# Another order of work in a gated cross-attention and mixture-of-experts kernel

### Which function is being tuned?

```python
def reference(x, ctx, mask, g_xattn, g_ffn, ...):           # x, ctx: (64, 64, 128) fp32
    q = _layernorm(x) @ Wq + bq                              # head dim 8
    k, v = ctx @ Wk + bk, ctx @ Wv + bv
    s = _layer_norm_scores(q @ k.T / sqrt(128))              # (s - mean) / (std + eps), ddof 1
    attn = softmax(s + where(mask, -1e-32, 0))
    x = x + tanh(g_xattn) * (tile(attn @ v, 16) @ Wout + bout)
    n = _layernorm(x)
    score = sigmoid(n @ router_w.T)                          # 64 experts, 8 groups
    # best 4 groups by the sum of their top 2, best 8 experts in them, weights normalised times 2.5
    routed = sum_e c[:, e] * (square(relu(n @ up_w[e])) @ down_w[e])
    shared = square(relu(n @ shared_up_w)) @ shared_down_w
    return x + tanh(g_ffn) * (routed + shared)
```

### What was edited?

TensorE makes wq's product ahead of the transposes of x, and the three bias products behind the product m2 and no longer behind the softmax; VectorE takes the two biases right after the variance of the scores. Of the casts of the up weights (eight pieces), VectorE keeps piece 0, ScalarE piece 1, ahead of rw_hi, and GpSimd's transfers take six pieces in place of four. The first subtraction of the up weights and rw_lo move from VectorE to GpSimd, the former ahead of its cast transfers. Both units of pair 0 start before the sums of squares. Ten up pairs in place of 13 precede the downs, and the other seven stand between them. The squares follow a list by relu. A few more warming products are spread over the attention.

```diff
--- before.py
+++ after.py
@@ -106,18 +106,17 @@
     return range(index_of(piece.start, chunks), index_of(piece.stop - 1, chunks) + 1)
 
 
-AHEAD = 13
-UP_AFTER = {1: 13, 2: 14, 3: 15, 4: 16}
+AHEAD = 10
+UPS_BEFORE = {1: (10,), 2: (11, 12), 3: (13,), 4: (14,), 5: (15,), 6: (16,)}
+SQUARES_BY = {2: 1, 5: 2, 8: 3, 9: 5, 10: 7, 12: 8, 13: 10, 14: 11, 15: 13, 16: NPAIR}
 ROUTED_WEIGHTS = 7
 SHARED_WEIGHTS = 2
-SQ_EARLY = 5
-SQ_LEAD = 6
 G_LEAD = 3
-WARM = [7, 0, 0, 0, 0, 0, 0]
-UP_HI_DVE = (0, 1)
-UP_HI_ACT = (2, 3)
-UP_LO_EARLY = 5
-UP_LO_REST = 6
+WARM = [6, 1, 1, 1, 2, 1]
+UP_HI_DVE = (0,)
+UP_HI_ACT = (1,)
+UP_LO_EARLY = 3
+UP_LO_REST = 5
 NG_T = 5
 OWN = 8
 SLOT_OF = [j % 3 for j in range(NPAIR)]
@@ -265,9 +264,9 @@
         kT_ps = bkA[:, 0:P]
         qT_ps = banks[:, 1, 0:P]
         m2_ps = o_ps[:, 0:2 * H]
-        bias_ps, bias_o_ps = banks[:, 3, 0:1], banks[:, 3, 1:2]
+        bias_ps, bias_o_ps = bkB[:, 0:1], bkB[:, 1:2]
         q_n = y_ps
-        sig_e, den = (banks[:, 0, c:c + NT] for c in (304, 308))
+        sig_e, den, neg_mean = (banks[:, 0, c:c + NT] for c in (304, 308, 312))
         p_ps = banks[:, 0:2, P:2 * P].rearrange("p i (t k) -> p i t k", k=SEQ)
         sc_ps = banks[:, 0:NT, 0:SEQ]
         vw_ps = [bank.rearrange("p (j c) -> p j c", c=2 * H) for bank in (o_ps, bkB)]
@@ -420,11 +419,15 @@
             pool.wait_ge(s_var, 1)
             pool.tensor_tensor(sigma[:], var_s[:], pos_half[:], ALU.pow).then_inc(s_sigma, 1)
 
+            up_low(pool, 0)
             for p in range(len(UP_PIECES)):
                 if p not in UP_HI_DVE and p not in UP_HI_ACT:
                     pool.dma_start(up_hi[:, UP_PIECES[p], :], up[:, UP_PIECES[p], :]).then_inc(s_hicast[p], 16)
 
-            for p in range(1, UP_LO_EARLY):
+            up_low(pool, 1)
+            pool.wait_ge(s_rwhi, 1)
+            pool.tensor_tensor(rw_lo[:], par("rwT"), rw_hi[:].bitcast(F32), ALU.subtract).then_inc(s_rwlo, 1)
+            for p in range(2, UP_LO_EARLY):
                 up_low(pool, p)
 
             pool.wait_ge(s_v2, 1)
@@ -481,6 +484,8 @@
             act.wait_ge(s_m2p, 1)
             act.wait_ge(s_tg, 1)
             act.activation(m2[:], m2_ps, ACT.Copy, scale=tg[:, 0:1]).then_inc(s_m2, 1)
+            for p in UP_HI_ACT:
+                up_high(act, act.copy, p)
             act.copy(rw_hi[:], par("rwT")).then_inc(s_rwhi, 1)
 
             for i in range(2):
@@ -496,8 +501,6 @@
             for i in range(2):
                 act.wait_ge(s_pTp, i + 1)
                 act.copy(pT[0:SEQ, i, 0, :], pT_ps[i][0:SEQ]).then_inc(s_pT0, 1)
-            for p in UP_HI_ACT:
-                up_high(act, act.copy, p)
 
             act.wait_ge(s_bias, 1)
             for i in range(2):
@@ -533,19 +536,12 @@
 
             act.wait_ge(s_logit, 1)
             act.activation(score[:], logit[:], ACT.Sigmoid).then_inc(s_score, 1)
-            relu(0)
             done = 0
-            for j in range(1, AHEAD):
+            for j in range(NPAIR):
                 relu(j)
-                if done < min(SQ_EARLY, (j + 1) // 2):
-                    square(done)
-                    done += 1
-            for k in range(NPAIR):
-                while done < min(NPAIR - len(UP_AFTER) + sum(v < k for v in UP_AFTER), k + SQ_LEAD + 1):
-                    square(done)
-                    done += 1
-                if k in UP_AFTER:
-                    relu(UP_AFTER[k])
+                for s in range(done, SQUARES_BY.get(j, done)):
+                    square(s)
+                done = SQUARES_BY.get(j, done)
 
 
         @block.vector
@@ -555,6 +551,9 @@
             dve.tensor_scalar(cmat[:, 0:H], ident[:], -1.0 / H, None, ALU.add).then_inc(s_cmat, 1)
             dve.tensor_copy(cmat[:, H:2 * H], ident[:]).then_inc(s_cmat, 1)
 
+            dve.wait_ge(s_wqcp, 1)
+            dve.tensor_copy(wq_c[:], wqc_ps).then_inc(s_wqc, 1)
+
             dve.wait_ge(l_x, 16)
             for t in range(NT):
                 dve.bn_stats(stats[:, t, :], x_s[:, t, :]).then_inc(s_stats, 1)
@@ -564,9 +563,6 @@
                 dve.bn_aggr(mv[:, t, :], stats[:, t, :]).then_inc(s_mv, 1)
             dve.wait_ge(s_mv, NT)
             dve.tensor_scalar(ve[:], mv[:, :, 1], LN_EPS, None, ALU.add).then_inc(s_ve, 1)
-
-            dve.wait_ge(s_wqcp, 1)
-            dve.tensor_copy(wq_c[:], wqc_ps).then_inc(s_wqc, 1)
 
             dve.wait_ge(s_yp, 1)
             dve.wait_ge(s_rstd1, 1)
@@ -591,6 +587,11 @@
             dve.wait_ge(s_scmv, NT)
             dve.tensor_scalar(var_s[:], sc_mv[:, :, 1], float(SEQ) / (SEQ - 1), 0.0, ALU.mult, ALU.max).then_inc(s_var, 1)
 
+            dve.tensor_scalar(neg_mean, sc_mv[:, :, 0], -1.0, None, ALU.mult).then_inc(s_negm, 1)
+            dve.wait_ge(s_biasp, 2)
+            dve.wait_ge(s_tg, 1)
+            dve.tensor_scalar(bias_c[:], bias_ps, tg[:, 0:1], None, ALU.mult).then_inc(s_bias, 1)
+            dve.tensor_scalar(bias_o[:], bias_o_ps, par("bout"), tg[:, 0:1], ALU.add, ALU.mult).then_inc(s_bias, 1)
             for p in UP_HI_DVE:
                 up_high(dve, dve.tensor_copy, p)
             dve.wait_ge(s_sigma, 1)
@@ -603,8 +604,8 @@
                 dve.scalar_tensor_tensor(out=z_s[:, t, :], in0=sc_ps[:, t, :], scalar=rz[:, t:t + 1],
                                          in1=mask_t[:, t, :], op0=ALU.mult, op1=ALU.add).then_inc(s_z, 1)
                 if t == 0:
-                    dve.scalar_tensor_tensor(out=shift[:], in0=sc_mv[:, :, 0], scalar=-1.0, in1=rz[:],
-                                             op0=ALU.mult, op1=ALU.mult).then_inc(s_shift, 1)
+                    dve.wait_ge(s_negm, 1)
+                    dve.tensor_tensor(shift[:], neg_mean, rz[:], ALU.mult).then_inc(s_shift, 1)
 
             for i in range(2):
                 two = slice(2 * i, 2 * i + 2)
@@ -618,13 +619,6 @@
             for i in range(2):
                 dve.wait_ge(s_pTp, i + 1)
                 dve.tensor_copy(pT[SEQ:P, i, 1, :], pT_ps[i][SEQ:P]).then_inc(s_pT1, 1)
-            dve.wait_ge(s_biasp, 2)
-            dve.wait_ge(s_tg, 1)
-            dve.tensor_scalar(bias_c[:], bias_ps, tg[:, 0:1], None, ALU.mult).then_inc(s_bias, 1)
-            dve.tensor_scalar(bias_o[:], bias_o_ps, par("bout"), tg[:, 0:1], ALU.add, ALU.mult).then_inc(s_bias, 1)
-            up_low(dve, 0)
-            dve.wait_ge(s_rwhi, 1)
-            dve.tensor_tensor(rw_lo[:], par("rwT"), rw_hi[:].bitcast(F32), ALU.subtract).then_inc(s_rwlo, 1)
 
             dve.wait_ge(s_bias, 1)
             for i in range(2):
@@ -782,17 +776,17 @@
 
             keep_warm(x2c_ps, WARM[0])
 
-            pe.wait_ge(s_ident, 1)
-            pe.wait_ge(l_x, 16)
-            for t in range(NT):
-                ins = pe.transpose(xT_ps[:, tile(t)], x_s[:, t, :], ident[:])
-            ins.then_inc(s_xTp, 1)
-
             pe.wait_ge(s_cmat, 2)
             pe.wait_ge(l_pa, 16)
             pe.matmul(wqc_ps, cmat[:, 0:H], par("wq"), start=True, stop=True).then_inc(s_wqcp, 1)
             pe.wait_ge(s_pad, 2)
             pe.matmul(kT_ps, bk_pad[:].rearrange("p t d -> p (t d)"), ones_row[:], start=True, stop=False)
+
+            pe.wait_ge(s_ident, 1)
+            pe.wait_ge(l_x, 16)
+            for t in range(NT):
+                ins = pe.transpose(xT_ps[:, tile(t)], x_s[:, t, :], ident[:])
+            ins.then_inc(s_xTp, 1)
             keep_warm(banks[:, 3, :], WARM[1])
 
             pe.wait_ge(s_wqc, 1)
@@ -805,10 +799,11 @@
             for t in range(NT):
                 ins = pe.matmul(kT_ps[t * DP:(t + 1) * DP], wk_pad[:], ctxT[:, tile(t)], start=False, stop=True)
             ins.then_inc(s_kTp, 1)
+            keep_warm(banks[:, 3, :], WARM[2])
 
             pe.wait_ge(s_q, 1)
             pe.transpose(qT_ps, q_pad[:].rearrange("p t d -> p (t d)"), ident[:]).then_inc(s_qTp, 1)
-            keep_warm(banks[:, 3, :], WARM[2])
+            keep_warm(banks[:, 3, :], WARM[3])
 
             pe.wait_ge(s_qT, 1)
             pe.wait_ge(s_kT, 1)
@@ -821,20 +816,21 @@
             pe.wait_ge(l_pb, 16)
             pe.wait_ge(s_wc, 1)
             pe.matmul(m2_ps, par("wvT"), wout_both, start=True, stop=True).then_inc(s_m2p, 1)
+            pe.matmul(bias_ps, wout_c, par("bv"), start=True, stop=False)
+            pe.matmul(bias_ps, cmat[:, 0:H], par("bout"), start=False, stop=True).then_inc(s_biasp, 1)
+            pe.matmul(bias_o_ps, par("wout"), par("bv"), start=True, stop=True).then_inc(s_biasp, 1)
             for i in range(2):
                 pe.matmul(x2h_ps[i], cmat[:, 0:H], xT[:, HALF[i]], start=True, stop=False)
             pe.wait_ge(s_m2, 1)
             pe.wait_ge(s_ctxv, 1)
             for i in range(2):
+                if i == 1:
+                    pe.wait_ge(s_bias, 2)
                 for b in range(2):
                     ins = pe.matmul(vw_ps[i][:, b, :], ctxT_v[:, i, b, :], m2[:], start=True, stop=True)
                 ins.then_inc(s_vwp, 1)
 
             pe.wait_ge(s_z, NT)
```

(21 more changed lines are left out.)

### What did one profiled run look like?

How to read it: one execution, slowest core, us unless ns; L and a number is a source line. 1 busy time by engine, 2 the same in 40 slices (tenths; PEclk the granted TensorE clock), 3 DMA queues, 4 the chain that set the end, 5 groups by cost and what they waited for, 6 DMA issues and landing times.

```text
span 80.7 us, 1043 instructions; the slowest of 8 cores (78.5 to 80.7 us)
## 1 busy us (share of the span) xinstructions
PE 71.6 (89%) x314; PEld 53.5 (66%) x314; DVE 59.9 (74%) x139; ACT 43.7 (54%) x60; POOL 41.0 (51%) x55
## 2 busy tenths in 40 slices
PE   6978899894999999999999999999998879879930
PEld 2265777692997888888887658888867548548420
DVE  2273568895207899986995299999999999998070
ACT  4246123886407297999898997786998000000000
POOL 6413099469871220394043548993396694870000
PEclk9998555999755699999999999999999999999999
DMA  0879899961799799700058707707774976950003
GB/s 9 242 178 216 272 315 328 344 147 34 198 393 242 227 372 424 287 0 0 0 191 319 272 10 260 260 0 256 268 260 154 361 264 229 345 205 0 0 0 130
DMA packets 5477, 16.17 MB, mean 200 GB/s; under 512 B 864, under 2 KB 1376, under 8 KB 5472
## 3 DMA queue, kind: packets, MB, share of 16 engines
q0 software_dynamic: 3024, 10.36, 37.1%
q1 hardware_dynamic: 2304, 5.49, 23.7%
q10 hardware_dynamic: 144, 0.26, 0.9%
HBM read 6.67 MB, written 0.26 MB: 86 GB/s over the span
## 4 chain that ended last, share of the span: by engine, by line
PE 53%; DVE 12%; POOL 11%; issue 10%; DMA 4%; POOLq 3%; ACT 2%; DVEq 0%; ACTq 0%
PE banks L884 11%; PE banks L878 10%; PE banks L879 10%; PE banks L897 6%; DMA x_s<-in_x_tok 4%; POOL g_hi L443 4%; POOL g_lo L458 4%; PE banks L913 3%; POOLq L142 3%; PE banks L906 3%; PE banks L907 3%; POOL sigma L421 2%; PE banks L930 1%; POOL rstd L417 1%; ACT ctxT_v L508 1%
## 5 line engine op out<-in xcount | busy, mean ns | idle before, releaser
L878 PE MATMUL banks<-x_hi,up_hi 128*128 128x512 f32 x34 | 15.2, 448 | 0.0
L884 PE MATMUL banks<-x_lo,up_hi 128*128 128x512 f32 x34 | 14.2, 423 | 0.0
L879 PE MATMUL banks<-x_hi,up_lo 128*128 128x512 f32 x34 | 14.0, 412 | 0.0
L356 POOL TENSOR_TENSOR up_lo<-up_raw,up_hi 128x512 fp32r<-128x512 f32 (+1 forms) x7 | 10.1, 1454 | 6.2 <-DVE vw L743 4.4
L528 ACT ACTIVATE own<-banks 128x1024 f32<-128x1024 f32 x10 | 10.0, 1029 | 3.6 <-PE banks L884 3.5
L655 DVE TENSOR_TENSOR own<-own,banks 128x1024 f32<-128x1024 f32 x8 | 9.7, 1216 | 2.5 <-ACT own L532 2.5
L906 PE MATMUL banks<-g_hi,dn_hi 128*128 128x512 f32 x28 | 11.0, 393 | 0.0
L907 PE MATMUL banks<-g_hi,dn_lo 128*128 128x512 f32 x28 | 11.0, 392 | 0.0
L913 PE MATMUL banks<-g_lo,dn_hi 128*128 128x512 f32 x26 | 9.0, 427 | 2.2 <-POOL g_lo L458 1.5
L532 ACT ACTIVATE own<-own 128x1024 f32<-128x1024 f32 x10 | 10.2, 1055 | 0.0
L443 POOL DMA_DIRECT2D g_hi<-own x7 | 3.9, 551 | 9.1 <-DVE own L655 9.1
(11 more groups left out here) (162 smaller groups left out, 132.8 us busy)
## 6 DMA issues: line engine op xcount, KB each, us to landing
g_hi<-own POOLq DMA_DIRECT2D x7, 512.0 KB, 3.1
g_hi<-up_raw POOLq DMA_DIRECT2D x4, 512.0 KB, 3.4
up_raw<-in_up SPq DMA_DIRECT2D x3, 512.0 KB, 8.4
g_hi<-dn_raw POOLq DMA_DIRECT2D x3, 512.0 KB, 3.3
dn_raw<-in_dn SPq DMA_DIRECT2D x2, 640.0 KB, 5.1
dn_hi<-dn_raw POOLq DMA_DIRECT2D x2, 640.0 KB, 7.6
up_hi<-in_up POOLq DMA_DIRECT2D x3, 256.0 KB, 4.9
up_raw<-in_up SPq DMA_DIRECT2D x1, 640.0 KB, 11.7
```

The costliest lines, as they stand in the source:

```text
L356: eng.tensor_tensor(up_lo[:, UP_PIECES[p], :], up_raw[:, UP_PIECES[p], :], up_hi[:, UP_PIECES[p], :].bitcast(F32), ALU.subtract).then_inc( ...
L878: pe.matmul(h, up_hi[:, i, :], x_hi[:], start=True, stop=False)
L879: pe.matmul(h, up_lo[:, i, :], x_hi[:], start=False, stop=False)
L884: ins = pe.matmul(h, up_hi[:, i, :], x_lo[:], start=False, stop=True)
```

### How long did it take before?

| what | value |
|---|---|
| median of 3 runs | 83.05 us (82.94 to 84.38) |
| the profiled execution's own time | 82.81 us |
| its span, slowest core (5) | 80.7 us |
| spans of the 8 cores | 78.5 to 80.7 us |
| PE / DVE / ACT / POOL busy | 89% / 74% / 54% / 51% |

### What happened to the run time?

The kernel now needs 5.9% more time.

| kernel | median, us | ratio to the kernel before, 95% interval |
|---|---|---|
| before | 83.69 (4 runs) | 1 |
| changed | 88.62 (4 runs, 87.36 to 90.06) | 1.059 (1.030 to 1.088) |

The account below looks back on a forecast made before the run. Two chains were taken to set the end: VectorE, nearly full after the logits, and TensorE beside it almost without pause. Gains of 2.5 + 1.5 = 4 us, some 0.5 us given back by TensorE, gave 79.6 us, between 77.9 and 81.4 us.

Parts of the forecast that it names:

- New small costs (warm products, later cast requests and down loads) I take to lie in slack: Across the kernel: warm products, later cast requests and later down loads were assumed to fit in slack; no time charged.
- The way to a slower end that the prediction did name: GpSimd's added work makes up pieces or rw_lo late: 83.2 us; slower by over 2% was given 0.03.
- Two of its signs: Signs of the slower end: the start wins nothing, and the squares only move the wait from VectorE to TensorE.
- Logits 2 to 3 us earlier: Start, up to the logits: work moved out and two up units ahead of the sums; 2.5 us in the sum.
- the forecast's 4: Sum on VectorE: 2.5 + 1.5 = 4 us, of which TensorE gives some 0.5 us back.
- 1.5 us had been forecast: Before the logits: squares of x expected some 1.5 us earlier, x_hi some 0.7 us earlier.
- I take 1.5 us off the two waits of 3.4 us: VectorE after the logits: waits of 0.93 us (routed weights' transposes) and 2.46 us (ScalarE square) shrink by 1.5 us.
- squares 3 and 4, which the prediction names: ScalarE's order after the logits: squares 3 and 4 now behind relu 9, the reason given for 1.5 us off VectorE's waits.

### Why was the prediction wrong?

Forecast were 79.6 us; measured were 88.62 us against 83.69 us before, a ratio of 1.059.

**The main cause is late down weights.** The weights of the down projection are loaded, rounded by a cast transfer that GpSimd requests, and subtracted from the unrounded ones on VectorE. Their loads wait for the last cast transfer of the up weights. The change made six such transfers of four and put a subtraction of GpSimd ahead of their requests, and on the core read here the loads went out at 26.57 us instead of 19.58 us. VectorE then idled 4.20 us for the first down cast, where it had not waited before. Two runs show it, in both directions: with the loads released by the first cast transfer instead of the last, and nothing else altered, the changed kernel took 84.92 us (1.018 of the kernel before, 1.005 to 1.031), some 4 of the lost 6 points, and no core waited for the down cast; and the new dealing of casts alone, put into the kernel before, made that one slower, 85.31 us (1.033, 1.012 to 1.054), with waits of up to 3.69 us for the same cast.

**The step that failed: "New small costs (warm products, later cast requests and down loads) I take to lie in slack".** The prediction put these costs at nothing, without following the wait from the last cast to the load, to the load's own cast, to VectorE's subtraction. Before, the first down cast was requested at 23.94 us and used at 34.65 us, 10.7 us later. A load 7.0 us later and a slower landing (6.3 us from the request of the loads to that of the cast, against 4.4 us) left 1.8 us of it, and the cast needed 7.1 us to land (32.84 to 39.95 us). The 7.0 us are not the dealing alone: 2.0 us of them are the late start of the stage ahead, below. The way to a slower end that the prediction did name, up pieces or rw_lo arriving late, did not happen: TensorE waited for neither on the core read. Two of its signs did, by other ways: the start won nothing, and a wait moved from VectorE to TensorE.

**Logits 2 to 3 us earlier: this term, 2.5 us of the forecast's 4, came to nothing.** That work would leave the way from attention to logits was right: it took 5.32 us in place of 8.17 us. But 1.1 us of these 2.85 us came from TensorE's granted clock, 1.00 in place of 0.50 while the products of the logits ran, and the squares followed the start of attention 0.96 us earlier where 1.5 us had been forecast. The gain was lost ahead of it: the eight small products of the centred wq with x took 1.85 us on all eight cores, in place of 1.03 to 1.06 us on seven of eight, and started later too, so that the variance of the scores came 2.0 us later. From variance to attention all eight cores took 6.7 to 8.1 us in place of 5.9 to 6.3 us: the bias products and more warming products had been put on TensorE ahead of the softmax's transposes, and VectorE waited for these. Over the eight cores the logits came at 24.1 to 25.5 us, not before the 22.3 to 24.2 us of the kernel before. The prediction put the warming products at nothing and never asked what six instead of seven at the start, and more behind, do to it. With seven in the changed kernel five cores started fast (1.03 us for the eight small products) and had their logits at 22.1 to 22.7 us, where seven of eight had them at 23.0 to 24.2 us before; the kernel still took 87.72 us, since the down weights were late all the same and its slowest core had started slowly.

**"I take 1.5 us off the two waits of 3.4 us": gained and given back.** Of the two waits in which VectorE idled behind the logits, that of 2.46 us for a square did go, though not for the reason given: squares 3 and 4, which the prediction names, stood no later in ScalarE's order before (behind relu 7 and relu 9, now both behind relu 9). The square waited for was the fifth, counted from 0, and that one did move, from behind relu 12 to behind relu 10. But GpSimd had used the wait for its first subtraction of the down weights (44.30 to 45.59 us). Without it VectorE's first low part, the subtraction that gives what rounding left of a result, meets two such subtractions of GpSimd, and takes 3.96 us in place of 1.22 us; TensorE waits 3.97 us behind it, and VectorE 2.37 us for the square that follows from that. With the casts dealt out as before in the changed kernel, and so no late weights, this low part still took 4.0 us on all eight cores (85.90 us); with the order of relus, squares and products of before put back instead, it took 1.22 to 1.33 us on the three cores with little wait for the down cast, which ended at 77.9 to 81.0 us, and 4.0 us on the other five, at 82.9 to 85.0 us (86.23 us). A long wait for the weights thus brings the long low part too, and the two costs do not simply add.

**What is settled and what is open.** With all three undone (loads released early, order of before, eight warming products) the kernel took 83.46 us, 1.010 (1.001 to 1.019) of the kernel before: these three account for nearly all of the loss. The six of its cores that started fast took 78.4 to 79.9 us, where seven cores took 80.0 to 80.7 us before and one 78.5 us; the two that started slowly, 81.6 and 80.8 us, set the time. What is left of the change is worth a microsecond at most there, and no run separates it from the early loads and from the higher granted clock around the logits. No run took the early bias products or the later warming products back alone, so their price is read only from the stage between variance and attention, and what raised the clock at the logits stays open. Why a core starts slowly in one run and not in another was not settled: one core of eight did in the kernel before, and five of eight in the same kernel with only its casts dealt out anew, which come behind that stage.

### What carries over to other kernels?

Before transfers are added to a queue, follow what waits for the last of them: here a load that nobody missed for 10 us stood behind it, and its own cast and a subtraction behind that. A wait of VectorE can be the time in which GpSimd does its share; whoever removes it should look at what GpSimd does at that moment. A gain between two events should be checked against the clock in both: here 1.1 of 2.85 us were the clock's. In a program on eight cores the slowest counts, so a fix that helps five of eight shows in their spans and not in the time.

### What did the runs show of the hardware?

- Beside subtractions of GpSimd a subtraction of VectorE lasted until these were through and then about its own time: 0.68 us became 2.41 us, 1.22 us became 3.96 to 4.0 us, and one of the latter ended 1.1 us after GpSimd's second subtraction, not its first, though the request of a transfer (0.57 us) lay between the two. The Trainium skill (SBUF — State Buffer, "SBUF: two separate sides") says that the port pair of the two engines is an exclusive lock held for the whole instruction, against which the other fully blocks. The trace agrees with such a lock; that VectorE let two of them pass is this case's own number.
- The start of TensorE varies from core to core in one execution. With six warming products (the changed kernel and the three variants that kept six) 28 of 32 cores took 1.85 us for the eight small products, with seven in the changed order two of eight took 1.85 us and one 1.34 us, with eight two of eight took 1.85 us; the others took 1.03 us. With seven in the order of before, one of eight in one execution and five of eight in another took 1.88 us, the others 1.03 to 1.06 us. The granted clock read 1.00 from 4 to 10 us on a core that was slow and 0.81 on one that was fast. The Trainium skill (TensorE: Matmul & The Clock Gate, "Part 1: The HAM clock gate (the "warmup" mystery)") says that a gate halves the array's clock until activity releases it, and that the moment differs from run to run. The durations here, nearly two to one, agree with that; the granted clock read for the same microseconds does not show it.
- The same down loads landed later in the changed kernel: 4.4 us from their request to that of their first cast before and 6.3 us after. What slowed them was not separated.
- The twelve products of the logits and what follows took 2.72 us from the first product to the logits at a granted clock of 0.50 (1.2 GHz) and 1.61 us at 1.00 (2.4 GHz).
